# Attention in one unrolled sequence, its value product with 16-bit halves, and the splitting of queries on GpSimd

**Trace summary.** The page is one execution under the profiler, slowest core; times in us unless marked ns, Lnnn a source line. Parts: engine busy times, 40 slices in busy tenths (PEclk is TensorE's granted clock), DMA queues, the critical chain, the costliest instruction groups (busy, mean ns, idle before and its releaser), DMA issues.

```text
span 2605.1 us, 49291 instructions
## 1 busy us (share of the span) xinstructions
PE 2534.3 (97%) x16994; PEld 2082.6 (80%) x16994; DVE 1992.9 (77%) x2810; ACT 1724.3 (66%) x2473; POOL 107.4 (4%) x123
## 2 busy tenths in 40 slices
PE   8999999979999999999999999999999999998996
PEld 6888878858888888888888888888888888887774
DVE  4334411179999999999999999999999999975776
ACT  4333222338888888888888888888888888884231
POOL 1000001140000000000000000000000000002100
PEclk9999999989999999999999999999999999999997
DMA  8676556431111202111121111202111120106331
GB/s 283 213 246 215 187 148 195 147 105 40 56 49 49 69 26 79 45 49 57 37 79 39 55 49 49 69 25 79 45 49 57 37 79 20 46 22 216 101 93 33
DMA packets 154957, 230.45 MB, mean 88 GB/s; under 512 B 13412, under 2 KB 111748, under 8 KB 154916
## 3 DMA queue, kind: packets, MB, share of 16 engines
q1 hardware_dynamic: 144388, 192.54, 22.7%
q0 software_dynamic: 10528, 37.37, 4.6%
HBM read 133.36 MB, written 96.52 MB: 88 GB/s over the span
## 4 chain that ended last, share of the span: by engine, by line
PE 72%; DVE 4%; DMA 2%; issue 1%; ACT 1%; POOL 0%; SPq 0%; DVEq 0%; ACTq 0%; POOLq 0%
PE out_acc L829 27%; PE scores L852 24%; PE probs_t_psum L842 17%; PE attn_acc L1439 4%; DMA raw_area<-heads_scratch 2%; DVE piece_mins L938 1%; DVE probs_lo L962 1%; PE gate_up_psum L1413 1%; DVE probs_hi L958 1%; DVE o_split L1378 0%; PE down_psum L1426 0%; ACT o_split L1225 0%; PE q_t_psum L1403 0%; DVE abs_max L1290 0%; DVE work L1295 0%
## 5 line engine op out<-in xcount | busy, mean ns | idle before, releaser
L900 ACT ACTIVATE probs_t<-probs_t_psum 128x1024 fp32r<-128x1024 f16 (+1 forms) x960 | 933.0, 1029 | 267.0 <-PE probs_t_psum L842 267.0
L829 PE MATMUL out_acc<-probs_t,values_area 128*128 128x512 f32 (+1 forms) x2880 | 798.4, 410 | 0.0
L852 PE MATMUL scores<-keys_area,queries_area 128*128 (+1 forms) x3072 | 698.9, 376 | 18.6 <-ACT probs L909 12.8
L852 PEld LDWEIGHTS scores<-keys_area,queries_area 128*128 128x128 f32 x3072 | 573.7, 190 | 147.0 <-ACT probs L909 14.3
L938 DVE TENSOR_REDUCE piece_mins<-scores 128x1 f32<-128x1024 f32 (+2 forms) x768 | 567.7, 795 | 114.6 <-PE scores L852 114.6
L909 ACT ACTIVATE probs<-scores,row_shift 128x1024 f32<-128x1024 f32 (+1 forms) x512 | 525.9, 1033 | 73.6 <-DVE row_shift L943 73.6
L829 PEld LDWEIGHTS out_acc<-probs_t,values_area 128*128 128x128 f32 (+1 forms) x2880 | 503.1, 189 | 85.5
L962 DVE SCALAR_TENSOR_TENSOR probs_lo<-probs,row_factor,probs_hi 128x1858 f16<-128x1858 f32 x256 | 555.6, 2170 | 9.0
L842 PE MATMUL probs_t_psum<-ident,probs_hi 128*128 128x128 f16 (+1 forms) x3840 | 489.8, 221 | 0.3 <-ACT probs_t L900 0.3
L842 PE MATMUL probs_t_psum<-ident,probs_lo 128*128 128x128 f16 (+1 forms) x3840 | 484.2, 219 | 0.0
L842 PEld LDWEIGHTS probs_t_psum<-ident,probs_hi 128*128 128x128 f16 (+1 forms) x3840 | 366.6, 99 | 97.9 <-issue 70.9
(11 more groups left out here) (156 smaller groups left out, 1770.4 us busy)
## 6 DMA issues: line engine op xcount, KB each, us to landing
keys_area<-keys_scratch SPq DMA_DIRECT2D x32, 929.0 KB, 6.0
values_scratch<-wo_area SPq DMA_DIRECT2D x56, 512.0 KB
keys_scratch<-wo_area SPq DMA_DIRECT2D x48, 512.0 KB
values_area<-values_scratch SPq DMA_DIRECT2D x64, 384.0 KB, 3.3
queries_scratch<-q_rows SPq DMA_DIRECT2D x32, 512.0 KB, 2.9
queries_area<-queries_scratch SPq DMA_DIRECT2D x64, 256.0 KB, 2.7
heads_scratch<-out_rows SPq DMA_DIRECT2D x64, 256.0 KB, 2.0
raw_area<-heads_scratch SPq DMA_DIRECT2D x64, 256.0 KB, 2.7
```

The lines of the kernel that those rows point to most:

```text
L829: last = nc.tensor.matmul(oacc[:], vs[0:n, c, a, :], pt[0:n, c % PT, b, :], start=c == 0 and k == 0, stop=c == CHUNKS - 1 and k == 2)
L852: last = nc.tensor.matmul(sc[:, n, 0:cols], qs[i.par][:, u // 2, a, (u % 2) * P:(u % 2 + 1) * P], rhs, start=k == 0, stop=k == 2)
L900: nc.scalar.activation(pt[0:n, c % PT].rearrange("p h n -> p (h n)"), tb[0:n, c % TB, :], ACT.Copy).then_inc(e_done, 1)
```

**Starting point.**

| what | value |
| --- | --- |
| time, median of three runs | 2607.32 us (2606.69 to 2608.29) |
| the profiled execution: its span | 2605.1 us |
| its busy time: TensorE, VectorE, ScalarE, GpSimd | 2534.3, 1992.9, 1724.3, 107.4 us |
| projection, 130 to 520 us: TensorE busy | 388.5 of 390 us |
| attention, 1200 to 1800 us: TensorE, VectorE, ScalarE, GpSimd busy | 600.0, 550.4, 495.5, 0 of 600 us |
| granted TensorE clock there | 1.00 of full |
| start of attention, 560 to 600 us: TensorE busy, granted clock | 32.9 of 40 us, 0.84 |
| copy of transposed probabilities (L900, ScalarE) | 960, mean 1029 ns |
| value product (L829), matmuls | 2880 |
| probabilities' high part, low part (L958, L962, VectorE) | 256 each, mean 1217 and 2170 ns |

**Reference program.**

```python
x = x + cross_attention(layernorm(x), ctx)        # x: 4 x 256 x 512, ctx: 4 x 1601 x 512, fp32
# inside: 32 query heads, 4 key/value heads, head size 128, 1857 keys (256 of x, 1601 of ctx)
scores = jnp.einsum('bqhgd,bkhd->bhgqk', q, k) * scale
attn = jax.nn.softmax(scores.astype(jnp.float32), axis=-1).astype(q.dtype)
out = jnp.einsum('bhgqk,bkhd->bqhgd', attn, v)
out = out.reshape(b, q_len, N_HEADS * HEAD_DIM)
return out @ Wo
# then: x = x + quantized_ffn(layernorm(x))
```

**Patch.**

- Values are kept unsplit in the DRAM scratch. In attention they are loaded as fp32; VectorE takes their largest magnitude, GpSimd reduces it over the partitions, VectorE makes a power-of-two factor of it, and GpSimd scales the values and writes two float16 parts, once for four groups. The factor is undone when the product is taken out of PSUM.
- The transposed probabilities are copied out as float16, not as fp32r.
- The queries' two parts are made on GpSimd, not on ScalarE and VectorE. The copying out of projected values takes no subtraction.
- The row minimum takes two reductions (1024 and 833 columns), not three (1024, 512, 321).
- Attention is unrolled in Python, without a loop. Six extra matmuls behind each of the first three units (keep_warm) are gone. Of Wo, four pieces are prefetched in attention, not six.

```diff
-        self.values = sb("values_area", 2 * KC * 512)
...
-                                nc.vector.tensor_tensor(v_out(s)[:, :, LO, :], op[:, s, :].rearrange("p (g d) -> p g d", g=KVH),
-                                                        v_out(s)[:, :, HI, :].bitcast(F32), ALU.subtract).then_inc(o_lo, 1)
+                                nc.vector.tensor_copy(v_out(s, 1), op[:, s, 256:512]).then_inc(o_lo, 1)
...
-        pt = sb("probs_t", [P, PT, 2, 512], F32R)
+        pt = sb("probs_t", [P, PT, 2, 512], F16)
+        ident = sb("ident16", [P, P], F16)
+        vraw = sb("v_raw", [P, CHUNKS, D], F32)
+        vs = sb("v_split", [P, 2, 2, CHUNKS, D], F16)
+        vmax = sb("v_max", [P, 2], F32)
+        vmul = sb("v_mul", [P, 1], F32)
+        vdiv = sb("v_div", [P, 2], F32)
...
+            def split_values(j):
+
+                flat = vraw[:].rearrange("p c d -> p (c d)")
+                hi, lo = (vs[:, j % 2, part].rearrange("p c d -> p (c d)") for part in (HI, LO))
+                pool.wait_ge(v_max, j + 1)
+                nc.gpsimd.partition_all_reduce(vmax[:, 1:2], vmax[:, 0:1], P, bass.bass_isa.ReduceOp.absmax).then_inc(v_all, 1)
+                pool.wait_ge(v_mul, j + 1)
+                nc.gpsimd.tensor_scalar(flat, flat, vmul[:], None, ALU.mult).then_inc(v_scaled, 1)
+                wait(pool, pv_done, CHUNKS * 4 * (j - 1))
+                pool.wait_ge(v_scaled, j + 1)
+                nc.gpsimd.tensor_copy(hi, flat).then_inc(v_hi, 1)
+                pool.wait_ge(v_hi, j + 1)
+                nc.gpsimd.tensor_tensor(lo, flat, hi, ALU.subtract).then_inc(v_lo, 1)
+
+            def split_queries(i):
+
+                q = qs[i % 2]
+                pool.wait_ge(q_ld[i % 2], 16 * (i // 2) + 16)
+                nc.gpsimd.tensor_copy(q[:, :, HI, :], q[:, :, LO, :].bitcast(F32)).then_inc(q_hi, 1)
+                pool.wait_ge(q_hi, i + 1)
+                nc.gpsimd.tensor_tensor(q[:, :, LO, :], q[:, :, LO, :].bitcast(F32), q[:, :, HI, :].bitcast(F32), ALU.subtract).then_inc(q_lo, 1)
...
+            split_values(0)
+            for i in range(GROUPS):
+                if i + 1 < GROUPS:
+                    split_queries(i + 1)
+                if i < EARLY:
+                    if i == 0:
+                        for par in range(2):
+                            pool.wait_ge(sh.q_st[par], 16 * (HEADS // 2 + 1))
+                    split_wo(i)
+                if i % 4 == 2 and i // 4 + 1 < B * KVH:
+                    split_values(i // 4 + 1)
...
+            def load_v(j):
+
+                wait(sp, v_lo, j)
+                sp.dma_start(vraw[:, 0:CHUNKS - 1, :], v_rows[j, 0:CHUNKS - 1].rearrange("c p n -> p c n")).then_inc(v_ld, 16)
+                sp.dma_start(vraw[0:LAST, CHUNKS - 1, :], v_rows[j, CHUNKS - 1, 0:LAST, :]).then_inc(v_ld, 16)
...
+            def value_product(g, c):
+                n = rows_of(c)
+                if c == 0:
+                    pe.wait_ge(v_lo, g // 4 + 1)
+                    wait(pe, o_taken, g)
+                pe.wait_ge(e_done, CHUNKS * g + c + 1)
+                for t, (a, b) in enumerate(PAIRS):
+                    last = nc.tensor.matmul(oacc[:], vs[0:n, g // 4 % 2, a, c, :], pt[0:n, c % PT, b, :],
+                                            start=c == 0 and t == 0, stop=c == CHUNKS - 1 and t == 2)
+                last.then_inc(pv_done, 1)
...
-            def keep_warm():
-
-
-                for _ in range(WARM):
-                    nc.tensor.matmul(oacc[:], qs[0][:, 0, HI, 0:P], ks[:, 0, HI, 0:512], start=True, stop=True)
...
+            def least(k, half):
+
+                dve.wait_ge(qk_done, 2 * k + half + 1)
+                wait(dve, shift_done, k - 1)
+                nc.vector.tensor_reduce(mins[:, k % 2, half:half + 1], piece_of(2 * k + half), AX.X, ALU.min).then_inc(min_done, 1)
+
+            def row_shift(k):
+                dve.wait_ge(min_done, 2 * k + 2)
+                wait(dve, exp_done, 2 * (k - 1))
+                nc.vector.tensor_tensor(shift[:, k % 2:k % 2 + 1], mins[:, k % 2, 0:1], mins[:, k % 2, 1:2], ALU.min).then_inc(shift_done, 1)
...
+                wait(dve, o_st[g % 2], 16 * (g // 2))
+                nc.vector.tensor_scalar(ob[:, g % 2, :], oacc[:], vdiv[:, g // 4 % 2:g // 4 % 2 + 1], None, ALU.mult).then_inc(o_taken, 1)
+
+            def values_largest(j):
+                dve.wait_ge(v_ld, 32 * j + 32)
+                wait(dve, v_all, j)
+                nc.vector.tensor_reduce(vmax[:, 0:1], vraw[:].rearrange("p c d -> p (c d)"), AX.X, ALU.max, apply_absolute_value=True).then_inc(v_max, 1)
+
+            def values_scale(j):
+
+                dve.wait_ge(v_all, j + 1)
+                nc.vector.tensor_scalar(vmax[:, 1:2].bitcast(I32), vmax[:, 1:2].bitcast(I32), 0x7F800000, None, ALU.bitwise_and).then_inc(v_step, 1)
+                dve.wait_ge(v_step, 2 * j + 1)
+                wait(dve, o_taken, 4 * (j - 1))
+                nc.vector.tensor_scalar(vdiv[:, j % 2:j % 2 + 1], vmax[:, 1:2], V_TINY, 1.0 / V_SCALE, ALU.max, ALU.mult).then_inc(v_step, 1)
+                dve.wait_ge(v_step, 2 * j + 2)
+                wait(dve, v_scaled, j)
+                nc.vector.reciprocal(vmul[:], vdiv[:, j % 2:j % 2 + 1]).then_inc(v_mul, 1)
+
+            dve.wait_ge(pads_zero, 1)
+            values_largest(0)
+            for k in range(SLOTS):
+                if k % UNITS == 2 and 0 <= k // UNITS - 2 < GROUPS:
+                    take_out(k // UNITS - 2)
+                if unit(k):
+                    least(k, 0)
+                    least(k, 1)
+                    row_shift(k)
+                if k == 0:
+                    values_scale(0)
+                if unit(k - 1):
+                    factor(k - 1)
+                    hi_part(k - 1)
+                    lo_part(k - 1)
+                if k % 16 == 7 and k // 16 + 1 < B * KVH:
+                    values_largest(k // 16 + 1)
+                if k % 16 == 9 and k // 16 + 1 < B * KVH:
...
```

More of the change, by code:

```diff
@@ L26 @@
 BLOCKS = CTX // 512
-EARLY = 6
+EARLY = 4
+V_TINY = 2.0 ** -100
 EPS = 1e-5
@@ L610 @@
 GROUPS = B * KVH * 4
-WARM = 6
 UNITS = 4
-STEPS_G = CHUNKS
+NU = GROUPS * UNITS
 P_SCALE = 2.0 ** 14
+V_SCALE = 2.0 ** 14
+TB, LAG, PT = 3, 3, 5
+TURN_AT = {0: (2, (11, 12, 13, 14)), 1: (1, (0, 1, 2)), 2: (1, (3, 4, 5, 6)), 3: (1, (7, 8, 9, 10))}
+SLOTS = NU + 5
 def rows_of(c):
@@ L655, in attend @@
-        o_st, turn = sh.o_st, sem("sp_turn")
+        pv_done, o_taken = sem("pv_done"), sem("o_taken")
+        t_done, e_done = sem("pt_done"), sem("pt_taken")
+        id_made = sem("id16_made")
+        o_st = sh.o_st
         def wait(eng, s, value):
-            if not isinstance(value, int) or value > 0:
+            if value > 0:
                 eng.wait_ge(s, value)
[L662 to L703, removed]
+        def piece_of(p):
+            slot = p % 2
+            return sc[:, 2 * slot:2 * slot + 2, :].rearrange("p b n -> p (b n)")[:, 0:1024 if p % 2 == 0 else KEYS - 1024]
@@ L705, in attend, with unit, turns @@
+        def unit(k):
+            return 0 <= k < NU
+        def turns(k):
+            back, chunks = TURN_AT[k % UNITS]
+            g = k // UNITS - back
+            return [(g, c) for c in chunks] if 0 <= g < GROUPS else []
         block = stack.enter_context(nc.Block())
@@ L795, in _ @@
+            sp.wait_ge(pads_zero, 2)
+            load_v(0)
             for par in range(2):
                 sp.wait_ge(sh.q_st[par], 16 * (HEADS // 2 + 1))
-            turn_of(0, 1, first=True)
-            with sp.Fori(1, B * KVH - 1) as j:
-                turn_of(j, bass.ds(sp.snap((j + 1) % 2), 1))
-            turn_of(B * KVH - 1, 0, last=True)
-            store_o(GROUPS - 2, 0)
+            for k in range(SLOTS):
+                g, u = k // UNITS, k % UNITS
+                if u == 0 and g + 1 < GROUPS:
+                    wait(sp, qk_done, 8 * g)
+                    load_q(g + 1)
+                if k % 16 == 0 and k // 16 + 1 < B * KVH:
+                    wait(sp, qk_done, 32 * (k // 16))
+                    load_k(k // 16 + 1)
+                if k % 16 == 6 and k // 16 + 1 < B * KVH:
+                    load_v(k // 16 + 1)
+                if u == 3 and 0 <= g - 2 < GROUPS - 2:
+                    store_o(g - 2)
@@ L805, in _, with scores, turn @@
                 sp.dma_start(sh.raw[:, g * HID:(g + 1) * HID], o_scr[g]).then_inc(sh.o_ld[g], 16)
-            store_o(GROUPS - 1, 1)
+            store_o(GROUPS - 1)
         @block.tensor
         def _(pe):
-            pe.wait_ge(id_made, 2)
+            def scores(k, half):
+                g, u, p = k // UNITS, k % UNITS, 2 * k + half
+                wait(pe, exp_done, p - 1)
+                for n in range(2):
+                    key0 = 1024 * half + 512 * n
+                    cols = min(512, KCOLS - key0)
+                    for t, (a, b) in enumerate(PAIRS):
```

(131 more changed lines are left out.)

213 lines of the change are left out of this document (66 added, 147 removed).

**Outcome.** Change in run time: +0.84%.

The changed kernel takes 2629.05 us (median of 4 runs, 2626.01 to 2629.61), the kernel before 2607.31 us. The ratio is 1.0084 (95% interval 1.0066 to 1.0102): 22 us slower, where 2557 us, 50 us faster, was forecast. The profiled execution spans 2627.9 us.

The account below looks back on a forecast made before the run. The prediction took TensorE to bound attention, with VectorE coming to share the bound. From 2607 us it took 80 for the value product, added 20 for GpSimd's hindrance and 10 for the start: 2557 us, range 2520 to 2640.

Parts of the forecast that it names:

- That TensorE bounds attention: In attention, TensorE is busy all the time and the chain of waits holds nothing else; about 27.9 us a group.
- what the 16-bit product saves: Value product in attention: matmuls fall from 243 to about 215 ns, 28 ns x 2880, 80 us at best.
- That GpSimd's work would cost VectorE about 1 us a group and the end 20 us: In attention, GpSimd, busy about 4 us a group, makes VectorE share the bound, which gives back 20 us.
- the merging as a pure saving of 0.15 us a unit: Row minimum in attention: VectorE loses one of three reductions, worth 0.15 us a unit.
- That the start would pay 10 us: At the start, VectorE first waits for values and the warming matmuls are gone; costs 10 us.
- The strongest rival: Mid attention: VectorE waits 15 times for an 18 us reduction, 10 us each; about 2700 us; chance of slower 0.20.

**Why the prediction was wrong.**

The main cause of the outcome: a running instruction of GpSimd holds some of VectorE's operations back, and the change gave it three long ones, of 5.1, 2.5 and 5.5 us, for every set (the four groups, 16 units, that share their values), beside a VectorE that was 92% busy before. In the set looked at closely they held four operations of VectorE back for 5.8 us in all, single ones for up to 2.04 us. With these passes cut to two columns and nothing else changed (the values of 14 of the 16 sets stay unsplit, so this is a measurement and no usable kernel) it took 2543 us instead of 2629; with the same passes whole, but cut into 15 pieces each, 2549 us.

**That TensorE bounds attention, and what the 16-bit product saves: right.** I forecast 80 us from 28 ns a matmul. The product alone, put into the kernel before and fed with other numbers than the values, took 2524.6 us beside 2608.0: 83 us. A set went from 111.7 to 106.4 us, with the weight load at 98 ns instead of 189. By the Trainium skill (TensorE: Matmul & The Clock Gate, section Weight-path perf modes — Fast Weight Load (FWL) and DoubleRow) the quick load is on with 128 weights whose type is not FP32; the trace agrees, with 98 ns for 128 x 128 weights in float16 against 189 ns for 32-bit ones.

**That GpSimd's work would cost VectorE about 1 us a group and the end 20 us: this is the step that failed.** I had spread GpSimd's busy time evenly, some 4 us a group, and let it take a part of VectorE's slack. Two things were wrong with that. Its amount was low: GpSimd was busy 141 of 600 us, 6.6 us a group, as the scaling of 1920 columns takes 5.13 us and I had priced the passes by a copy at 1.0 us and a subtraction at 2.7 us for 1024, and as its work on the queries is itself held by VectorE (their subtraction took 2.2 us on average, 1.26 alone). And the amount is not what counts. With the passes short VectorE still was busy 564 of 600 us, which leaves it some 0.4 us a unit (an estimate from that figure). That takes up many short holds, but not 5.8 us of them within two units. The passes stretched a set from 106.8 to 112.6 us, 5.8 us or 1.45 us a group, and over 80 us in all, where I had 20. When they were cut in pieces GpSimd needed 28.8 us a set and not 13.2, and the loss fell to 0.2 us a set (107.05 against 106.82).

So the account nearly closes with the runs: 2524.6 us for the product alone, 81 us for the passes in 14 sets, 6 us for what the maximum and the rest add to these sets (106.8 us, not 106.4), 15 us in the first set and 5 us after the last unit make 2632 us, against 2629 measured.

The hold shows best on a tiny operation. Merging the row minimum from three pieces into two also turned its last step from an operation with scalar operands into one with two tensor operands. This step, row_shift, takes 0.16 us alone, took up to 2.20 us while GpSimd ran, and stands on the way from scores over exponentials to the next scores, so that TensorE stood 1.8 and 2.7 us in the set looked at. With it put back into the old form, and all else kept, the kernel took 2603.3 us, 26 us less; 22 us of that lie in attention, the rest behind it, where nothing was changed. I had read the merging as a pure saving of 0.15 us a unit; it freed VectorE's time, of which TensorE needed none, and exposed the path. By the Trainium skill (SBUF — State Buffer, section Who interferes with whom) an operation of VectorE with two SBUF inputs contends with a GpSimd one that reads SBUF, as one in a 2-port mode does, and the later one blocks for the whole instruction. The trace agrees in which operations are held: row_shift, with two, 2.20 us against 0.16; the writing of the probabilities' high part (probs_hi) 2.13 against 1.19; the reductions from PSUM 2.14 us beside GpSimd, not stretched. The same section has the loser block rather than share, which is what the pieces show. In one point the measurement differs: behind the scaling row_shift came free 1.5 us before its end.

TensorE's clock adds some of it. In 13 of the 14 later sets it fell to half (1.2 GHz) once, in the one shown here for 3.4 us, after TensorE had stood for 1.2 and 2.7 us in two units running. The windows of this set (us from the start; granted clock in the third column from the end):

```profile
1183.00:1193.20 10.20, 7.29 (x57) 5.15 (x57) 10.06 (x8) 6.23 (x11) 9.90 (x5) 0.99 0.11 28
1193.20:1203.80 10.60, 10.60 (x66) 8.03 (x67) 9.61 (x10) 9.22 (x13) 1.20 (x1) 0.85 0.00 0
1203.80:1207.20 3.40, 3.40 (x36) 2.40 (x35) 3.23 (x6) 2.38 (x4) 0.00 (x0) 1.00 0.02 5
```

A clock of 0.85 over 10.6 us is 3.2 us at half: some 1.6 us of TensorE's work a set. With the passes shortened or cut into pieces no set between 650 and 2280 us shows it: it comes with the waits and is not a cause of its own. How much of the 5.8 us it carries no run changed by itself, but the sets tell it. In the kernel without maximum and reduction five of the 14 sets show the fall and took 110.9 to 111.5 us, the nine others 109.6 to 109.7. In the changed kernel the only set without it took 111.9 us, the others 112.1 to 113.2. So a fall costs 0.8 to 1.5 us of a set, by estimate. Why that one set kept its clock is open; TensorE stood 1.8 and 2.7 us in it, too.

**That the start would pay 10 us: near in size, and in part by luck.** I had let VectorE wait for the values, and TensorE run without the extra matmuls. VectorE did wait 13.7 us for the first values, but its first row_shift came only 0.7 us later than before. The first set lost 8.5 us against the kernel before; with only the product changed it took 109.3 us, so the changed kernel is 15 us from what it could be there. TensorE stood 28.8 us behind row_shift and the exponentials between 530 and 660 us, 12.8 before. The long passes, the splitting of Wo and the missing matmuls share that stretch, and their parts were not separated; cutting the passes into pieces did not help there (127.1 us, not 124.7), as TensorE then stood 13.5 us for queries that GpSimd split late.

**What the forecast did not have:** 5.1 us more after the last unit. Two pieces of Wo fewer are prefetched during attention, and the output stage has a granted clock of 0.91, not 0.93; none of the runs isolates it, and the other kernels with the same prefetch show 283.3 to 287.4 us there, beside 289.3 here and 284.2 before. So the prefetch alone does not account for it; the cause stays open.

**The strongest rival, that VectorE would wait for the reduction over partitions: wrong.** The reduction runs 0.4 to 1.4 us, some 6 us after the maximum is ready, and VectorE asks for its result two units after the maximum. VectorE waited for it once in the whole kernel, 2.6 us at 614 us, for the second set. With the reduction kept and the passes shortened the loss was gone. It pointed to the right engine, and to the wrong instruction on it. Taking maximum, reduction and factor away did give 40 us (2588.6 us), but only beside the long passes. The likely reading, not tested apart, is that the maximum's 2.14 us on VectorE are slack that is missing when the hold begins.

**What to carry to other kernels.**

Work moved to GpSimd beside a busy VectorE is not priced by its sum but by how long its single instructions hold VectorE, against VectorE's slack: cut it into pieces before judging the move. Here the changed kernel with its passes in pieces took 2549 us, 57 us less than the kernel before, although GpSimd spent twice the time. See, too, what waits behind the pieces on GpSimd. Look at the small operations between two large ones on the critical path and give them forms that GpSimd does not hold; here one column of two tensor operands was worth 22 us of attention. And where one part of a change frees an engine that was not the bound, test the other part alone: the product in 16 bits by itself was the whole gain (83 us), though it needs values in two float16 parts, and that run did not pay for making them.

**What was not expected of the hardware.**

- An operation on one column per partition (row_shift) was held 2.0 us when it had two tensor operands, and never (272 to 275 ns in 256 cases) when the same numbers came as scalar operands.
- The hold need not last to the end of GpSimd's instruction. Behind the scaling, row_shift came free 1.5 us before it ended, and the next operation, probs_hi, took 2.13 us, not 1.19; behind the subtraction row_shift came free at its very end. Why the two differ was not tried.
- The hold works both ways. GpSimd's copy of 512 columns of queries takes 0.61 us alone, and up to 2.57 us beside VectorE's long passes.
- On GpSimd a scaling by a per-partition factor (5.13 us for 1920 columns) takes twice as long as a copy to float16 of the same columns (2.48 us) and nearly as long as a subtraction with two inputs (5.54 us). A piece of 128 columns of it takes 0.60 us at the median and 0.92 us on average in the set looked at, which can hold waits for VectorE, where a fifteenth of 5.13 us would be 0.34.
- The reduction over partitions of one column comes some 6 us after its input is ready, though it runs about 1 us, and GpSimd's next ordinary operation starts some 7 us behind it; with the passes short, neither kept TensorE waiting in the later sets.
